# Differential attention: partial sums and turned maxima in one PSUM bank, another order of TensorE's work, and score operands of 64 rows

### What is the reference?

```python
Q1, Q2 = (Q[..., :Dh], Q[..., Dh:])
K1, K2 = (K[..., :Dh], K[..., Dh:])
A1 = jnp.einsum('bhqd,bhkd->bhqk', Q1, K1) * scaling
A2 = jnp.einsum('bhqd,bhkd->bhqk', Q2, K2) * scaling
A1 = jnp.where(causal, A1, neg_inf)
A2 = jnp.where(causal, A2, neg_inf)
attn = jax.nn.softmax(A1, axis=-1) - lam[None, :, None, None] * jax.nn.softmax(A2, axis=-1)
O = jnp.einsum('bhqk,bhkd->bhqd', attn, V)
```

### What does the change do?

The turned maxima go to columns 384 to 511 of `sb`, beside the partial sums in its first 272 columns, and TensorE writes them right behind these sums. VectorE evicts the maxima first, then the sums, and only then is the bank written again. T(6) moves ahead of the sums, and the products with v and the row scores behind them stand in another order. Both score passes take operands of 64 rows instead of 48 and 51; the rows that no load fills are cleared once, on VectorE (`q_s`, `k_s`) and GpSimd (`q_t`, zero instead of one), and the first loads wait for that.

```diff
--- before.py
+++ after.py
@@ -1964,7 +1964,7 @@
     G = BATCH * HEADS
     M2 = 64
     UNITS, TS, STEPS, DIAG = 12, 9, 6, 8
-    TROWS = DF_STACK + MAX_ROWS
+    MROW = 3 * P
     with stage(nc, "dh") as st:
         q_s = st.sb("q_s", [P, 2, SEQ], BF16)
         k_s = st.sb("k_s", [P, 2, SEQ], BF16)
@@ -1991,7 +1991,7 @@
         sb = st.ps("sb", [P, 512])
         tt = st.ps("tt", [P, 2, 2, 512])
         outp = st.ps("outp", [P, 512])
-        mask_loaded, cast, cleared = st.sem("mask_loaded"), st.sem("cast"), st.sem("cleared")
+        mask_loaded, cast, cleared, s_cleared = (st.sem(n) for n in ("mask_loaded", "cast", "cleared", "s_cleared"))
         s_loaded = [st.sem(f"s_loaded{i}") for i in range(2)]
         t_loaded = [st.sem(f"t_loaded{i}") for i in range(2)]
         max_stored = [st.sem(f"max_stored{i}") for i in range(2)]
@@ -2047,6 +2047,7 @@
 
                 sp.dma_start(mask[:], d["causal"]).then_inc(mask_loaded, 16)
                 sp.dma_start(gather[:], cst["gather_maps"]).then_inc(mask_loaded, 16)
+                sp.wait_ge(s_cleared, 2)
                 load_s(0, 0)
                 load_s(1, 1)
                 sp.wait_ge(cleared, 2)
@@ -2071,7 +2072,7 @@
                     todo = pieces(j)
                     for n, (qt, k0, tiles) in enumerate(todo):
                         for m in maps:
-                            rows = slice(m * M2, m * M2 + DF_STACK)
+                            rows = slice(m * M2, m * M2 + M2)
                             mm = pe.matmul(bank_of(m)[:, col:col + tiles * P], q_s[rows, par, qt * P:(qt + 1) * P],
                                            k_s[rows, par, k0 * P:(k0 + tiles) * P], start=n == 0 and not diag,
                                            stop=n == len(todo) - 1, skip_group_check=True)
@@ -2085,17 +2086,16 @@
                 def s_b(h, par, k):
                     if k == 0:
                         since(pe, ctx_kept, h - 2)
+                        since(pe, m_kept, h)
                         since(pe, s_max, UNITS * h)
-                    elif k == 1:
-                        since(pe, m_kept, h)
-                        pe.wait_ge(s_max, UNITS * h + 2)
                     else:
                         pe.wait_ge(s_max, UNITS * h + 2 * k)
                     score(lambda m: sb[:], k // 2, range(k % 2, k % 2 + 1), par)
 
                 def turn_max(h):
+                    pe.wait_ge(s_max, UNITS * (h + 1))
                     pe.wait_ge(m_split, h + 1)
-                    pe.matmul(sb[0:2 * MAX_ROWS * QT, 0:P], max_parts[:].rearrange("p m r t -> p (m r t)"), identb[:],
+                    pe.matmul(sb[0:2 * MAX_ROWS * QT, MROW:MROW + P], max_parts[:].rearrange("p m r t -> p (m r t)"), identb[:],
                               start=True, stop=True).then_inc(m_turned, 1)
 
                 def turned_scores(h, i, par, j):
@@ -2106,7 +2106,7 @@
                     slot, col = (TS * par + j) % 2, 0
                     for n, (kt, q0, q1) in enumerate(T_BANKS[j]):
                         for m in range(2):
-                            rows = slice(m * M2, m * M2 + TROWS)
+                            rows = slice(m * M2, m * M2 + M2)
                             mm = pe.matmul(tt[:, slot, m, col:col + q1 - q0], k_t[rows, par, kt * P:(kt + 1) * P],
                                            q_t[rows, par, q0:q1], start=n == 0, stop=n == len(T_BANKS[j]) - 1,
                                            skip_group_check=True)
@@ -2182,38 +2182,31 @@
                         s_a0(n2, p2)
                     times_v(h, par, 0)
                     T(5)
+                    T(6)
                     if prev:
                         if more:
                             pe.wait_ge(s_max, UNITS * (n1 + 1))
                         add_parts(h - 1)
+                    if more:
+                        turn_max(n1)
+                    times_v(h, par, 1)
                     if more2:
                         s_b(n2, p2, 0)
-                    times_v(h, par, 1)
-                    T(6)
-                    if more2:
                         s_a(n2, p2, 1)
-                    if more:
-                        turn_after(n1, more2)
                     T(7)
+                    times_v(h, par, 2)
                     if more2:
                         s_b(n2, p2, 1)
-                        s_a(n2, p2, 2)
-                    times_v(h, par, 2)
                     T(8)
                     if more2:
+                        s_a(n2, p2, 2)
+                    times_v(h, par, 3)
+                    if more2:
                         s_b(n2, p2, 2)
-                    times_v(h, par, 3)
 
                 def s_a0(h, par):
                     since(pe, s_max, UNITS * h - 1)
                     score(lambda m: sa[:, m, :], 3, range(2), par)
-
-                def turn_after(h, more2):
-                    if more2:
-                        pe.wait_ge(s_max, UNITS * (h + 1) + 2)
-                    else:
-                        pe.wait_ge(ctx_kept, h - 1)
-                    turn_max(h)
 
                 pe.wait_ge(cast, 2)
                 pe.wait_ge(mask_loaded, 32)
@@ -2230,10 +2223,9 @@
                     s_b(0, 0, k)
                 wait_s(1, 0, 1)
                 s_a0(1, 1)
+                turn_max(0)
                 s_b(1, 1, 0)
                 s_a(1, 1, 1)
-                pe.wait_ge(s_max, UNITS + 2)
-                turn_max(0)
                 s_b(1, 1, 1)
                 s_a(1, 1, 2)
                 s_b(1, 1, 2)
@@ -2244,6 +2236,8 @@
 
             @block.vector
             def _(dve):
+                dve.memset(q_s[:], 0.0).then_inc(s_cleared, 1)
+                dve.memset(k_s[:], 0.0).then_inc(s_cleared, 1)
                 dve.wait_ge(mask_loaded, 32)
                 dve.tensor_copy(maskb[:], mask[:].rearrange("p (o n) -> p o n", o=1).to_broadcast([P, 4, P])).then_inc(cast, 1)
                 dve.tensor_copy(identb[:], ident[:]).then_inc(cast, 1)
@@ -2279,7 +2273,7 @@
                 def keep_max(h, i, par):
                     dve.wait_ge(m_turned, h + 1)
                     since(dve, max_stored[1 - par], 96 * i)
-                    dve.tensor_copy(max_rows[:], sb[0:2 * MAX_ROWS * QT, 0:P]).then_inc(m_kept, 1)
+                    dve.tensor_copy(max_rows[:], sb[0:2 * MAX_ROWS * QT, MROW:MROW + P]).then_inc(m_kept, 1)
 
                 def keep_ctx(h):
                     dve.wait_ge(gathered, h + 1)
@@ -2301,14 +2295,13 @@
                         whole_max(n1, p1)
                     if more2:
                         take(n2, p2, 0, 0)
+                    if more:
+                        keep_max(n1, i if par == 0 else i + 1, p1)
                     if prev:
                         keep_ctx(h - 1)
                     if more2:
                         take(n2, p2, 0, 1)
                         take(n2, p2, 1, 0)
-                    if more:
-                        keep_max(n1, i if par == 0 else i + 1, p1)
-                    if more2:
                         take(n2, p2, 1, 1)
                         take(n2, p2, 2, 0)
                         take(n2, p2, 2, 1)
@@ -2319,9 +2312,9 @@
                     take(0, 0, k, 1)
                 whole_max(0, 0)
                 take(1, 1, 0, 0)
+                keep_max(0, 0, 0)
                 take(1, 1, 0, 1)
                 take(1, 1, 1, 0)
-                keep_max(0, 0, 0)
                 take(1, 1, 1, 1)
                 take(1, 1, 2, 0)
                 take(1, 1, 2, 1)
@@ -2404,7 +2397,7 @@
                     causal(h, 3, 8, (4,))
                     causal(h, 4, 9, (5, 7))
 
-                pool.memset(q_t[:], 1.0).then_inc(cleared, 1)
+                pool.memset(q_t[:], 0.0).then_inc(cleared, 1)
                 pool.memset(k_t[:], 1.0).then_inc(cleared, 1)
                 pool.memset(tile_max[:], -3.0e38).then_inc(cleared, 1)
                 pool.memset(v_s[:], 0.0).then_inc(v_clear, 1)
```

### What does the profiler show before the change?

One profiled execution on the slowest core, in us unless ns is written; L12 is line 12 of the kernel. 1 busy time (PEld: TensorE's weight loads), 2 busy tenths in 40 slices (PEclk: granted clock), 3 DMA queues, 4 the chain that ended last, 5 costly groups with the idle time before them and its releaser, 6 DMA issues. The chain is left out here.

```text
span 3158.5 us, 60245 instructions
## 1 busy us (share of the span) xinstructions
PE 2455.4 (78%) x20734; PEld 1552.3 (49%) x20734; DVE 2087.4 (66%) x3493; ACT 1548.1 (49%) x2590; POOL 890.9 (28%) x1311
## 2 busy tenths in 40 slices
PE   3699999999767777758679678647888888866667
PEld 1466676666535545537547437422332333334454
DVE  4688888888786576568696396456566556644554
ACT  1466666666444344338554254223444444443443
POOL 1443434343262153100070170112222222221220
PEclk7799999999888898879899898876777777878889
DMA  8566666666220011000120120041111111100000
GB/s 201 133 145 143 147 144 144 149 143 148 55 70 15 14 45 25 14 4 1 32 53 6 26 53 5 14 176 37 41 40 40 40 34 37 40 15 5 12 8 21
DMA packets 248665, 195.74 MB, mean 62 GB/s; under 512 B 60884, under 2 KB 213993, under 8 KB 246473
## 3 DMA queue, kind: packets, MB, share of 16 engines
q1 hardware_dynamic: 247976, 192.70, 24.5%
q10 hardware_dynamic: 544, 1.08, 0.3%
HBM read 112.69 MB, written 62.01 MB: 55 GB/s over the span
## 5 line engine op out<-in xcount | busy, mean ns | idle before, releaser
L2338 ACT ACTIVATE dh_probT<-dh_tt 128x1024 f32<-128x1024 f32 x288 | 291.5, 1028 | 369.2 <-PE dh_tt L2110 369.2
L772 DVE TENSOR_REDUCE ah_negmax<-ah_scores 128x1 f32<-128x1024 f32 x256 | 313.5, 1225 | 8.8
L2271 DVE TENSOR_REDUCE dh_tile_max<-dh_sa 128x8 f32<-128x1024 f32 x192 | 234.7, 1222 | 110.9 <-PE dh_sa L2075 110.5
L817 ACT ACTIVATE ah_prob<-ah_scores,ah_negmax 128x1024 f32<-128x1024 f32 x256 | 284.6, 1112 | 18.5 <-DVE ah_negmax L772 13.8
L669 PE MATMUL ah_turned<-ident_s,ah_prob 128*128 128x128 f32 x2048 | 273.9, 277 | 8.1 <-DVE ah_probT L757 7.6
L801 ACT ACTIVATE ah_probT<-ah_turned 128x512 f32<-128x512 f32 x256 | 153.7, 600 | 220.9 <-PE ah_turned L669 220.9
L847 POOL TENSOR_TENSOR ah_far<-ah_masks,ah_raw 128x512 f32<-128x512 f32 x128 | 134.3, 1049 | 404.4 <-ACT ah_raw L807 399.5
L669 PEld LDWEIGHTS ah_turned<-ident_s,ah_prob 128*128 128x128 f32 x2048 | 232.4, 146 | 23.0 <-issue 16.4
L2139 PE MATMUL dh_outp<-dh_probT,dh_v 128*32 128x512 f32 (+3 forms) x1536 | 236.8, 661 | 3.3 <-ACT dh_outT L2343 2.5
L757 DVE COPY ah_probT<-ah_turned 128x512 f32<-128x512 f32 x256 | 175.4, 685 | 30.1 <-PE ah_turned L669 30.0
L2271 DVE TENSOR_REDUCE dh_tile_max<-dh_sb 128x4 f32<-128x512 f32 x192 | 132.0, 688 | 91.9 <-PE dh_sb L2075 91.9
(11 more groups left out here) (500 smaller groups left out, 6022.1 us busy)
## 6 DMA issues: line engine op xcount, KB each, us to landing
aa_win<-ah_band SPq DMA_DIRECT2D x128, 256.0 KB, 4.2
ah_pwin<-aa_win SPq DMA_DIRECT2D x128, 192.0 KB, 3.3
ah_cwin<-aa_win SPq DMA_DIRECT2D x128, 192.0 KB, 3.6
ffn0a_v_prev<-ffn0a_v_own SPq DMA_DIRECT2D x14, 520.0 KB, 4.6
ffn1a_v_prev<-ffn1a_v_own SPq DMA_DIRECT2D x14, 520.0 KB, 4.4
dh_q_s<-df_qh SPq DMA_DIRECT2D x64, 96.0 KB
dh_k_s<-df_kh SPq DMA_DIRECT2D x64, 96.0 KB
dh_q_t<-df_qh SPq DMA_DIRECT2D x64, 96.0 KB, 2.4
```

Source lines behind the costliest of these rows:

```text
L772: dve.tensor_reduce(negmax[:, s % 2:s % 2 + 1], row, AX.X, ALU.max, negate=True).then_inc(max_ready, 1)
L817: act.activation(prob[:, s % 2, :], scores[:, s % 2, :, :].rearrange("p b c -> p (b c)"), ACT.Exp, bias=negmax[:, s % 2:s % 2 + 1], accum_ ...
L2271: dve.tensor_reduce(dst, src, AX.X, ALU.max).then_inc(s_max, 1)
L2338: act.activation(probT[:, j], tt[:, (TS * par + j) % 2], ACT.Exp).then_inc(exp_done, 1)
```

### What were the times without the change?

| | before |
|---|---|
| time, median of 3 (lowest to highest) | 3176.82 us (3174.72 to 3178.22) |
| the profiled execution's own time | 3160.18 us |
| span of the profiled execution | 3158.5 us |
| TensorE matmuls busy | 2455.4 us (78%) |
| VectorE busy | 2087.4 us (66%) |
| ScalarE busy | 1548.1 us (49%) |
| GpSimd busy | 890.9 us (28%) |
| granted TensorE clock, mean of the span | 0.869 |

### Faster or slower?

Faster: a run takes 3.4% less time than it did.

| | before | after |
|---|---|---|
| time, median of 4 runs each (lowest to highest) | 3175.86 us (3174.72 to 3178.22) | 3066.93 us (3061.31 to 3074.70) |
| ratio after / before, 95% interval | | 0.9661 (0.9646 to 0.9675) |
| span of the profiled execution | 3158.5 us | 3064.6 us |
| TensorE matmuls busy | 2455.4 us | 2366.4 us |
| granted TensorE clock, mean of the span | 0.869 | 0.893 |

The kernel became faster by 108.9 us, 3.4%; 3095 us was predicted, with 3055 to 3155 as the range.

The account below looks back on a forecast made before the run. TensorE was taken to set the pace at 20.48 us a head; 1.2 us from stops and 1.4 us from the clock made 2.6 us a head, times 31 heads 81 us, giving 3095 us, range 3055 to 3155.

Parts of the forecast that it names:

- Two stops become one of about 0.7 us, 1.2 us a head: TensorE's waits of 0.90 and 1.02 us around emptying `sb` were to leave one of about 0.7 us, saving 1.2 us a head.
- The clock stays up in most heads and gives back 1.4 of at most 3.0 us: Behind the `sb` stops, up to half of 6.06 us at lowered clock, 3.0 us a head, was to come back.
- A head can hardly be under 17.3 us, because of the stores of the maxima: From the maxima's eviction to the next head's first turned scores, 5.99 us may be a floor, keeping heads above 17.3 us.
- Operands of 64 rows should cost nothing, and so were left out of the sum: In the score matmuls, 64 rows were to cost nothing, since 48 and 51 rows both take 0.61 us at half clock.
- The clears cost a few us once: Clearing the operand rows was to cost a few us, once.
- The rival, a clock that falls earlier and stays down 1.8 us longer: Small matmuls beside the remaining stop lower the clock already there: 0.9 us a head lost, 3205 us; slower had chance 0.10.

### Why was the prediction right in direction and range, and where its steps were off?

The kernel became faster by 3.4%, 3066.93 us, and the main cause is TensorE's clock, not the stops as such. A head of differential attention became 3.36 us shorter (20.32 to 16.96 us). Of these, 2.28 us are the same matmuls at a mean granted clock of 0.90 in place of 0.78, and 1.08 us are idle time, with the matmuls counted that the trace after the change lacks. The prediction's sum was 1.2 us a head for the stops and 1.4 us for the clock, 81 us in all; the measured median lies 28 us below the time that this gave, and the clock is where it fell short. That the time still lies within 3055 to 3155 us is owed in part to the width of this range.

In what follows the sums are the partial sums that TensorE adds up in `sb`, T(n) is the n-th of the turned scores of a head, and "the emptying" is VectorE's reading of maxima and sums out of `sb`, for which the next score into that bank waits.

What lifts the clock is the new order of TensorE's work around the shared bank. That it does so through shorter stops is shown for a part of the gain and fits the rest. Five orders of the work, by the stops behind the sums in a head that was looked at, each followed by the mean clock of the heads and the length of a head:

| kernel | stops, us | clock | us a head |
|---|---|---|---|
| before | 0.90 + 1.02 | 0.78 | 20.32 |
| one bank alone | 1.10 + 0.89 | 0.78 | 20.32 |
| the change, product with v behind the emptying | 1.09 | 0.87 | 17.93 |
| the change | 0.54 | 0.90 | 16.96 |
| the change, T(7) also ahead of the score | 0.22 + 0.17 | 0.97 | 16.34 |

The third and the fifth row come from another chip than the rest, on which the kernel before took 3196.60 us; by ratios of the whole kernel's time, each to the kernel before on its own chip, the last three rows are 0.9748, 0.9661 and 0.9604. Those three kernels differ by the place of one piece of work each, with the intervals of neighbours (0.9718 to 0.9779, 0.9646 to 0.9675, 0.9574 to 0.9633) apart, so they show that work put over the emptying shortens a head. In the last of these steps the clock alone does it: with T(7) ahead too, a head's busy time is shorter than in the change (14.51 against 15.38 us), but its idle time is longer (1.83 against 1.59 us). The table's second row shows that the shared bank by itself gave nothing (ratio 1.0002, interval 0.9990 to 1.0014): it needs the new order, which puts a product with v (0.62 us) over the emptying and turned scores or a product between the row scores behind it.

The largest step, 2.4 of the 3.36 us, lies between the second row and the third. Over all heads the first stop is the same there (31.7 us in both), and the second is gone: row scores into `sa` wait 47.4 us for VectorE's maxima with the bank alone, and 27.4 us with the new order. That fits the table, but T(6) ahead of the sums, the tail of the order and the 64 rows differ between these two as well, and were not taken apart.

The stops of a head do not settle its clock alone. With the product behind the emptying, the clock was at 0.50 for 3.4 us behind a stop of 1.09 us in one head and for 6.7 us around one of 1.10 us in another. And in all five kernels a row score into `sa` waits some 0.9 us for VectorE's maxima in front of the sums. With T(7) ahead too, in the head that was looked at, this stop took 0.89 us, and the clock was at 1.00 for the 3.70 us behind it. So a stop of that length did not bring the clock down by itself.

In the heads that were looked at, TensorE was busy behind the stops for all of 6.06 us before the change and for 3.25 of 3.26 us after it, at a granted clock of 0.50, which is 1.2 GHz, and only then got 2.4 GHz back. By the Trainium skill, "TensorE: Matmul & The Clock Gate", section "What's actually happening", the throttled clock is the default, and activity releases it. The trace agrees.

Point by point:

- **Two stops become one of about 0.7 us, 1.2 us a head.** Right in mechanism and in size. The stop that is left measured 0.54 us. Over all heads TensorE's waits for an emptied `sb` fell from 52.5 to 15.9 us, 1.18 us a head, and its idle time by 1.08 us. (In the head that was looked at the two stops were longer than on average, 0.90 + 1.02 us.)
- **The clock stays up in most heads and gives back 1.4 of at most 3.0 us.** This is the term that was mis-sized, and its picture was wrong too: it gave 2.28 us, and the clock does not stay up in most heads but falls for a shorter time. It was at 0.50 for 3.26 us in the head that was looked at, and the mean clock of 0.90 stands, as an estimate, for 2 x (1 - 0.90) x 16.96 = 3.4 us at half clock in every head. The ceiling of 3.0 us was drawn from a single head with 6.06 us at half clock. The next head before had 10.2 us, and the mean clock of all heads before, 0.78, stands for 2 x (1 - 0.78) x 20.32 = 8.9 us.
- **A head can hardly be under 17.3 us, because of the stores of the maxima.** It was 16.96 us, and with T(7) moved ahead 16.34 us. The 5.99 us from the eviction to the next head's first turned scores were taken for a floor, but TensorE was busy behind the stops in that time. The 17.3 us also do not follow from the eviction coming 2.85 us earlier, which takes 20.48 us to 17.6 us. With T(7) moved ahead, T(0) did wait for the stores, in 24 heads and for 15.0 us in all, and the distance was 5.52 us in the head that was looked at. So the stores do set a limit, but a lower one than was taken.
- **Operands of 64 rows should cost nothing, and so were left out of the sum.** They cost nothing, but the reason given, equal durations of one matmul, left out that the clock can come out otherwise. Alone, in the old order, it went from 0.78 to 0.85 with them and the kernel took 3155.04 us, ratio 0.9935 (0.9912 to 0.9959). In the new order their effect is within the uncertainty: with 48 and 51 rows again the kernel took 3073.67 us, ratio 0.9677 (0.9651 to 0.9703), against 0.9661 (0.9646 to 0.9675). So the step was wrong for the old order and harmless for the change. Why the clock was higher with more rows in one order and not in the other is open; no run here separates it.
- **The clears cost a few us once.** The two on VectorE took 0.912 us each in the trace; the start of the stage in the trace varies by more than that between kernels, so their price in the total was not measured.
- **The rival, a clock that falls earlier and stays down 1.8 us longer.** It did not come: in the stretch of the sums, 2408.30 to 2410.30 in the head that was looked at, TensorE was busy for 2.00 of 2.00 us and the clock was 1.00.

### What carries over to other kernels?

Price a stop of TensorE not by its idle time but by what the clock does behind it: here 0.55 us more of stop cost 0.48 us more idle time and 0.49 us more busy time a head. Before splitting a span into busy and idle time, see that the matmuls recorded are as many as the kernel issues: 32 missing records looked like 0.15 us a head of idle time. Look for stops that stand close together, put independent matmuls over the emptying of a bank, and read the granted clock over all repetitions, not in one, before sizing the gain. Merging two uses of a bank can move the wait to the next score unless other work is put over it.

### What did the runs show of the hardware that was not expected?

With zero rows that change no result the granted clock was another: with 64 rows in place of 48 and 51 and no stop shortened it was 0.85 instead of 0.78 over the heads, though TensorE's waits for an emptied `sb` were 52.9 us in all, against 52.5 us before. Heads of one kernel, with the same order of work, can also differ in clock: before the change the mean clock from one eviction of maxima to the next was 0.84 and 0.74 in two that followed each other. And a higher clock is not all time: with the 64 rows 1.15 us a head of busy time came back, and 0.48 us of it went into waits.
